# Expert weights of the last layer: contiguous blocks per place, transfer under a flag

## The diff under test

Place j now takes the blocks 24j to 24j+23 one after the other, instead of j, j+8, j+16 and so on; rows, expert numbers and results of a block are addressed by the new block number. A row `fresh` holds 1 where a block's expert differs from that of the block before it. In the loop SyncE reads two registers per block, the flag and the expert number, and passes the flag as the condition of the transfer; the first transfer into each place is unconditional. The places, their number, the waits and the first mixture of experts stay as they are.

```diff
+        ebrow, fresh = sb("ebrow", [1, NB_], U32), sb("fresh", [1, NB_], U32)
...
-        def expert_weights(sp, b, j):
-            sp.dma_start(w13[:, j]..., d[f"m{layer}_w13"][bass.ds(b, 1)]...).then_inc(xs("w", j), 16)
+        def expert_weights(sp, b, j, cond=None):
+            sp.dma_start(w13[:, j]..., d[f"m{layer}_w13"][bass.ds(b, 1)]..., cond=cond).then_inc(xs("w", j), 16)
...
-                        step(v.tensor_copy(ebrow[:, :], psT[0][0:1, 0:NB_]))
+                        v.tensor_copy(ebrow[:, :], psT[0][0:1, 0:NB_])
+                        step(v.tensor_copy(slotv[0:1, 1, :], psT[0][0:1, 0:NB_]))
+                        v.tensor_tensor(fresh[:, 1:NB_], slotv[0:1, 1, 1:NB_], slotv[0:1, 1, 0:NB_ - 1], ALU.not_equal)
...
+            def block_at(p, j):
+                return R * p + j if capped else NR * j + p
...
-                    def weights(p, j):
-                        b = R * p + j
+                    def weights(p, j, first=False):
+                        b, new = block_at(p, j), None
                         if not capped:
+                            if not first:
+                                new = sp.value_load(fresh[0:1, bass.ds(b, 1)], min_val=0, max_val=1)
                             b = sp.value_load(ebrow[0:1, bass.ds(b, 1)], min_val=0, max_val=E - 1)
-                        expert_weights(sp, b, j)
+                        expert_weights(sp, b, j, new)
                     if not capped:
                         for j in range(R):
-                            weights(0, j)
+                            weights(0, j, first=True)
...
                         j, n = b % R, b // R
+                        w = block_at(n, j)
...
-                                             in_offset=bass.IndirectOffsetOnAxis(ap=tok[:, b:b + 1], axis=0)).then_inc(xs("xb", j), 16)
+                                             in_offset=bass.IndirectOffsetOnAxis(ap=tok[:, w:w + 1], axis=0)).then_inc(xs("xb", j), 16)
...
-                            b = pe.value_load(ebrow[0:1, bass.ds(R * p + j, 1)], min_val=0, max_val=E - 1)
+                            b = pe.value_load(ebrow[0:1, bass.ds(block_at(p, j), 1)], min_val=0, max_val=E - 1)
...
-                        a.dma_start(y.rearrange("(b p) d -> b p d", p=P)[bass.ds(R * p + j, 1)]..., yb[:, j, :]).then_inc(xs("y_stored", j), 16)
+                        a.dma_start(y.rearrange("(b p) d -> b p d", p=P)[bass.ds(block_at(p, j), 1)]..., yb[:, j, :]).then_inc(xs("y_stored", j), 16)
```

More of the change, by code:

```diff
@@ L1128, in stage_moe @@
         tok, dest = sb("tok", [P, NB_], U32), sb("dest", [P, NB_], U32)
-        ebrow = sb("ebrow", [1, NB_], U32)
+        ebrow, fresh = sb("ebrow", [1, NB_], U32), sb("fresh", [1, NB_], U32)
         gslot = None if capped else sb("gslot", [P, NT, K], U32)
@@ L1142, in stage_moe @@
         rs = r.sem
-        def expert_weights(sp, b, j):
-            sp.dma_start(w13[:, j].rearrange("p k i -> p (k i)"), d[f"m{layer}_w13"][bass.ds(b, 1)].rearrange("o p n -> (o p) n")).then_inc(xs("w", j), 16)
+        def expert_weights(sp, b, j, cond=None):
+            sp.dma_start(w13[:, j].rearrange("p k i -> p (k i)"), d[f"m{layer}_w13"][bass.ds(b, 1)].rearrange("o p n -> (o p) n"), cond=cond).then_inc(xs("w", j), 16)
             if capped:
@@ L1727, in store @@
                         a.wait_ge(xs("yb", j % 2), used(p, j) + 1)
-                        a.dma_start(y.rearrange("(b p) d -> b p d", p=P)[bass.ds(R * p + j, 1)].rearrange("o p d -> (o p) d"), yb[:, j, :]).then_inc(xs("y_stored", j), 16)
+                        a.dma_start(y.rearrange("(b p) d -> b p d", p=P)[bass.ds(block_at(p, j), 1)].rearrange("o p d -> (o p) d"), yb[:, j, :]).then_inc(xs("y_stored", j), 16)
                     for m in EARLY:
```

## The computation

```python
def _L1_ffn_ref(x, w_router, b_router, we_gate, we_up, we_down, ws_gate, ws_up, ws_down):
    topk_w, topk_idx = _route(x, w_router, b_router)          # 8 of 64 experts per token
    sort = jnp.argsort(topk_idx.reshape(-1))
    tok = sort // TOPK
    x_sorted = x_flat[tok]                                    # 16384 rows, sorted by expert
    g = jax.lax.ragged_dot(x_sorted, we_gate, group_sizes)
    u = jax.lax.ragged_dot(x_sorted, we_up, group_sizes)
    o = jax.lax.ragged_dot(jax.nn.silu(g) * u, we_down, group_sizes)
    y = jnp.zeros_like(x_flat).at[tok].add(o * w_sorted[:, None])
    return y + shared
```

## Baseline

| what | value |
|---|---|
| time, median of 3 runs | 2222.44 us (2219.83 to 2222.57) |
| profiled execution: its own time / its span | 2221.83 us / 2220.2 us |
| whole span, busy: PE / DVE / ACT / POOL | 79% / 69% / 48% / 56% |
| blocks of the last layer | from about 1739 us to 2044 us |
| 1800 to 1850 us: PE busy of 50 us, granted clock | 50.00 us, 1.00 |
| 1800 to 1850 us: share of the 16 DMA engines, GB/s | 1.00, 339 |
| blocks: traffic of the weights' queue / stores / gathers | 50.34 MB / 25.18 MB / 25.31 MB |
| chain that ended last, largest: PE L1633 / POOL L1612 / PE L1648 | 8% / 6% / 4% |

### One profiled run, no edit

How to read it: one execution, slowest core, us unless ns; L and a number is a source line. 1 busy time by engine, 2 the same in 40 slices (tenths; PEclk the granted TensorE clock), 3 DMA queues, 4 the chain that set the end, 5 groups by cost and what they waited for, 6 DMA issues and landing times. The chain is left out here.

```text
span 2220.2 us, 37054 instructions
## 1 busy us (share of the span) xinstructions
PE 1758.5 (79%) x10540; PEld 1189.1 (54%) x10541; DVE 1537.9 (69%) x3360; ACT 1056.6 (48%) x3013; POOL 1244.0 (56%) x999
## 2 busy tenths in 40 slices
PE   7698868889898777899978999979855899999000
PEld 6366633343433343577736778746532699998000
DVE  7699829999999979333356777757689544445643
ACT  1577647676757423233236777755314444443000
POOL 2588617777778730588704555546300466664776
PEclk9699989999999998899989999989876799999555
DMA  9121022211203025599630111000050699997333
GB/s 296 42 99 56 8 74 115 92 62 59 94 26 127 0 80 156 158 296 293 114 113 30 35 30 35 16 21 2 16 189 1 206 339 339 339 340 262 114 115 103
DMA packets 163769, 271.40 MB, mean 122 GB/s; under 512 B 28690, under 2 KB 97780, under 8 KB 162676
## 3 DMA queue, kind: packets, MB, share of 16 engines
q1 hardware_dynamic: 103028, 173.97, 23.7%
q0 software_dynamic: 30464, 68.19, 11.1%
q10 hardware_dynamic: 30144, 27.62, 3.6%
HBM read 218.17 MB, written 51.53 MB: 121 GB/s over the span
## 5 line engine op out<-in xcount | busy, mean ns | idle before, releaser
L1009 POOL TENSOR_TENSOR b_h<-b_h,b_bcb 128x1024 f32<-128x1024 f32 x128 | 301.6, 2357 | 115.4 <-DVE b_h L1074 115.0
L1586 POOL DMA_INDIRECT m1x_xb<-scratch_xn,m_tok x192 | 182.1, 948 | 262.0 <-issue 154.7
L1074 DVE TENSOR_TENSOR_SCAN b_h<-b_dA,b_pbx 128x1024 f32<-128x1024 f32 x128 | 292.6, 2286 | 4.4
L822 PE MATMUL b_psy<-b_h,ident 128*128 128x512 f32 x512 | 248.4, 614 | 54.5 <-POOL b_h L1009 54.5
L1633 PE MATMUL m1x_psh<-m1x_xe,m1x_w 128*128 128x128 f32 x1536 | 204.6, 277 | 0.0
L822 PEld LDWEIGHTS b_psy<-b_h,ident 128*128 128x128 f32 x512 | 93.8, 193 | 191.2 <-POOL b_h L1009 103.5
L1961 POOL TENSOR_TENSOR x_s<-x_s,x_rs 128x1024 f32<-128x1024 f32 x64 | 121.2, 1893 | 127.1 <-DVE x_rs L2127 127.1
L956 ACT ACTIVATE b_dA<-b_delta,b_A 128x504 f32<-128x504 f32 x256 | 166.1, 706 | 52.5 <-DVE b_h L1074 50.0
L1633 PEld LDWEIGHTS m1x_psh<-m1x_xe,m1x_w 128*128 128x128 f32 x1536 | 188.4, 193 | 0.1
L1775 DVE TENSOR_TENSOR m1x_hT<-m1x_sg,m1x_psh 128x128 f32<-128x128 f32 x192 | 55.4, 289 | 185.9 <-ACT m1x_sg L1721 185.9
L1068 DVE TENSOR_TENSOR b_pbx<-b_pdx,b_bcb 128x1024 f32<-128x1024 f32 x128 | 157.7, 1232 | 21.5 <-ACT b_pdx L939 14.8
(11 more groups left out here) (456 smaller groups left out, 4207.0 us busy)
## 6 DMA issues: line engine op xcount, KB each, us to landing
m1x_w<-in_m_w SPq DMA_DIRECT2D x192, 256.0 KB
b_bcb<-scratch_bc_rows SPq DMA_DIRECT2D x64, 512.0 KB, 4.7
scratch_y<-m1x_yb ACTq DMA_DIRECT2D x192, 128.0 KB
m_w<-in_m_w SPq DMA_DIRECT2D x64, 368.0 KB, 4.0
a_c<-in_ctxT SPq DMA_DIRECT2D x16, 512.0 KB, 4.5
m_w<-in_m_w SPq DMA_DIRECT2D x64, 128.0 KB, 4.1
x_area<-in_ctxT SPq DMA_DIRECT2D x32, 256.0 KB
m_w2all<-in_m_w SPq DMA_DIRECT2D x1, 8192.0 KB, 25.6
```

Source lines behind the costliest of these rows:

```text
L822: mm = pe.matmul(psy[:, k % 2, :], ident[:, :], h[:, u % HB, j, :], start=False, stop=(nq == NQ - 1 and j == CQ - 1))
L1009: q.tensor_tensor(hs, hs, bcb[:, 1, CQ * nq:CQ * nq + CQ], ALU.mult).then_inc(sem("hc"), 1)
L1074: v.tensor_tensor_scan(h[:, u % HB].rearrange("p j n -> p (j n)"), dA[:, u % DB].rearrange("p j n -> p (j n)"), pbx[:, :, :].rearrange("p ...
L1586: g.indirect_dma_start(out=xb[:, j, :], out_offset=None, in_=xn, in_offset=bass.IndirectOffsetOnAxis(ap=tok[:, b:b + 1], axis=0)).then_inc ...
```

## Measured

The edit cost 2.8% of the run time.

The changed kernel takes 2286.62 us (median of 8 runs, 2281.4 to 2292.72) against 2222.51 us (median of 8, 2219.83 to 2231.27): a ratio of 1.028, 95% interval 1.0261 to 1.0299. It is 64 us slower. The profiled execution took 2287.24 us, its span is 2285.6 us.

The account below looks back on a forecast made before the run. The prediction took TensorE to set the pace before the change and SyncE, at about 1.8 us per block against 1.55, after it. Its sum was 2222 + 48 (SyncE) + 1 (VectorE) = 2271 us, range 2230 to 2302.

Parts of the forecast that it names:

- TensorE sets the pace before, and removed transfers bring nothing: In the blocks' loop: TensorE's products start 1.55 us apart without waiting for weights; about 31 MB less traffic gains nothing.
- SyncE's own work before is 1.26 us per block: SyncE's loop before the change: 1.55 us per block less 0.29 us of waiting leaves about 1.26 us of work.
- The second read costs 0.60 to 0.70 us of SyncE: SyncE's loop: reading the flag repeats a load, register operations and gaps, adding an estimated 0.60 to 0.70 us per block.
- A transfer that isn't wanted is issued in half the time: SyncE's issue under a false flag: taking half the time lowers the mean per block by about 0.1 us, to 1.8.
- SyncE at 1.81 us per block, times 184: Blocks' loop: SyncE sets the pace once the lead is used up, 184 x (1.81 - 1.55) = 48 us slower.
- 0.7 us on VectorE: Ahead of the first block: VectorE's additional copy and comparison cost about 0.7 us.
- The way to the other side: SyncE's loop: overlapping reads or near-instant dismissal keep it under 1.55 us; time 2223 us, chance 0.12 for within 0.2%.

## Review

### Why the prediction came out right

The prediction was 2271 us, range 2230 to 2302, slower; measured were 2286.62 us. The main cause of the loss is that SyncE, the engine that issues the weights' transfers, reads a second register for each of 184 blocks and so needs 1.92 us per block where TensorE needs 1.55. With the new order of blocks but neither the flag's read nor the condition the kernel took 2225.13 us, with the read but no condition 2302.93 us, and with one word that holds flag and expert number, condition included, 2224.45 us. The mechanism came out as predicted; the size, 49 us predicted and 64 measured, did not, and several terms of the sum were off in both directions.

- **TensorE sets the pace before, and removed transfers bring nothing.** Right. With the condition kept and the flag's own read gone, the DMA engines' share fell from 1.00 to 0.77 and TensorE's rate stayed at 391 matmuls per 50 us; the blocks took 308.8 us against 308.9. The DMA share of 1.00 before did not mark the limit. The traffic saved was 33.04 MB, with 66 transfers left, where the prediction had about 31 MB with at most 71 left; 121 transfers of 0.262 MB would be 31.7.
- **SyncE's own work before is 1.26 us per block.** This came from subtracting its wait (52.6 us over 184 blocks) from the 1.55 us period. It held: with the new order, one read per block and unconditional transfers, the wait was 53.0 us and the time unchanged. A check on another kernel: with flag and number in one word the terms measured below give 1.26 + 0.11 + 0.085 - 0.17 = 1.29 us, and the wait of 43.4 us there leaves 1.31.
- **The second read costs 0.60 to 0.70 us of SyncE.** Slightly too small. With the flag read but not used, the transfers in the loop were issued 1.99 us apart, so the read costs 1.99 - 1.26 = 0.73 us. Its recorded parts are a load of 0.27 us, register operations of 0.15 and 0.03 us and an assertion of 0.02 us, 0.47 us in all. The register operation of 0.05 us that the prediction counted to the second read is not repeated: it carries the wait for TensorE and comes once per block in both kernels. Between these parts lie gaps of 0.04 us and more, which belong to the price: in one block from the trace the second load started 0.65 us after the first (1900.66 and 1901.31 us). Where the remaining 0.08 us per block go is left open. The Trainium skill, "DMA: Bandwidth & Descriptors", section "Latency and other measured facts", gives a `tensor_load` a floor of about 600 ns. The load's own record here is 0.27 us, below that figure, and the measurement decides; the read as a whole lengthened SyncE's loop by 0.73 us.
- **A transfer that isn't wanted is issued in half the time.** Wrong in size: its issue takes 0.08 us where a wanted one takes 0.33. Over 126 skipped of 184 that saves 0.17 us per block instead of 0.1. The condition's register work costs 0.11 us in return (0.153 against 0.042 us), for which the sum had no term.
- **SyncE at 1.81 us per block, times 184.** The mechanism is right, the term is mis-sized: it is 1.92 us (1.26 + 0.73 + 0.11 - 0.17 is 1.93). 184 x (1.92 - 1.55) is 68 us; the blocks' stretch, from the first gather of rows to the first gather of results, grew by 61.8 because the lead, the time by which SyncE's issues run ahead of TensorE's products, had to be used up first. The last weights' issue stood 8.9 us ahead of TensorE's last product with them before (2032.9 and 2041.8 us), and 2.4 us ahead after (2105.2 and 2107.6 us), which is 6.5 us not paid. The sum left that lead out, which partly offset the short period; that its total came as near as 15 us is in part luck.
- **0.7 us on VectorE.** Too much. Before, the step that reads the finished table began 0.46 us after TensorE's last weight load for it, now 0.78 us after: 0.3 us, since a part of the copy and comparison fits into a wait that was there. The blocks began 3.4 us later than before, and the other 3 us of that are not the change's: the profiled executions of the five kernels reach the first mixture of experts, which the change leaves alone, anywhere from 914.4 (before) over 917.4 (after) to 920.7 us.
- **The way to the other side: reads that overlap, or a dismissal that is nearly free, keep SyncE under 1.55 us.** The dismissal was cheap, at 0.08 us per issue, and wasn't enough: a block without a transfer still took 1.76 us. The reads did not overlap: the second load began 0.65 us after the first, behind the first's register operation and assertion.

In the change as a whole, the read cost 78 us of the blocks' stretch (386.5 against 308.6 us with it left out, all transfers unconditional in both) and the condition gave 16 us back (386.5 to 370.7), so 62 remained.

### What to carry to other kernels

Count the sequencer that issues transfers as an engine with a budget. Its wait per step of the loop is what it can take on before it sets the pace, and the step's period less that wait is its own work. Here the wait was 0.29 us of 1.55, and a register read cost 0.73. A sequencer's instructions are not counted as busy time in the profile, so an issuer can be close to the limit unseen. When a loop needs a second value per step, pack it into the word that is read anyway and take it apart in registers; and before saving traffic, see whether anything waits for it.

### What the runs showed of the hardware

- One more register read from SBUF lengthens SyncE's loop by 0.73 us (1.26 to 1.99 us per block), though its load is recorded with 0.27; two in succession are served one after the other, 0.65 us apart in the block that was read (1900.66 and 1901.31 us).
- A transfer under a false condition is issued in 0.08 us, and a true one in 0.33 us. The condition adds about 0.11 us of register operations, and taking the flag and the number out of one word another 0.085 us (0.153 to 0.238).
- With TensorE's matmuls down by about a fifth (391 to between 304 and 322 per 50 us), its granted clock stayed at 0.97 to 1.00, so the loss is waiting and hardly the clock; its busy time fell by only 10 to 14%.
